# A two-stage attention and expert block: three full turns for the local and latent scores, six-operation roots, products in halves and a new interleaving

## The edit

The latent and the local scores of a batch share three turns of 512 columns in each bank; the five turns of before are gone, with the same matmuls and masks in other places. The products with V follow in three groups, the local ones of two turns only once both their turns are read. `rsqrt` has six operations where it had seven, and the maximum with a small constant ahead of it is left out in five stages (the one in both finishes among them). The finish takes the square of the hyperbolic tangent as the squared norm in place of two products. Each GpSimd product or sum over 128 x 512 is two over 128 x 256, with a signal for each half. `ORDER` is a new one for every engine.

```diff
     "PE": [
-        "AA*AAn*qqqq*******hhn**qqqqaanaaaaaaooohhqqqqaoaaaaaaanooohhqqqqaoaaaaaaNaooFFohhoaaaaaaaaooppppppnomqqq",
+        "AA*AAn*qqqq*******hhn*qqqqa*naaaaaaaooohhoaqqaaqaaqaaaoonohohqNqqqFFaaaaaaaaooppopoppphhmaaaaaaaamoomNnm",
 ...
+        turns = [[(0, 0, 0), (0, 1, 192), (1, 0, 320)], [(1, 1, 0), (3, 1, 128)], [(2, 0, 0), (2, 1, 192), (3, 0, 320)]]
+        turn_of = {(c, kt): (v, o) for v, turn in enumerate(turns) for c, kt, o in turn}
 ...
-            def lat(b):
-                qk = QK2[b % 2]
-                yield
-                take(quad, ("lat", b), act_lat.at(b, "p"))
-                pslot["pl", b] = pq.take(("pl", b), pe_lat.at(b, "pv"))
-                w.wait_ge(*rows[b % 2].at(b // 2))
-                for i, j, r, o in tiles():
-                    m = 128 - 128 * (j % 2)
-                    mm(psq[o, i, 0:256], unit(r), MLT[r, m:m + 256], True, False)
-                for ee in range(2):
-                    for i in range(4):
-                        r = slice(32 * i, 32 * i + 32)
-                        last = mm(psq[64 * ee:64 * ee + 64, i, 0:256], qk[r, ee, 1280:1344], qk[r, ee, 512:768], False, True)
-                last.then_inc(*pe_lat.mark(b, "sc"))
-                yield
-                take(po, ("pol", b), act_lat.at(b, "ot"))
-                if not b:
-                    w.wait_ge(*dve_late.at(0, "gv1"))
-                w.wait_ge(*act_lat.at(b, "p"))
-                p = PQ[pslot["pl", b][0]]
-                for ee in range(2):
-                    for i in range(4):
-                        last = mm(pso[32 * i:32 * i + 32, 256 * ee:256 * ee + 256], GV[:, ee, i, :], p[:, i, 0:256], True, True)
-                last.then_inc(*pe_lat.mark(b, "pv"))
-
             def loc(b):
                 qk = QK2[b % 2]
 
-                def scores(c):
-                    k, ee = c // 2, c % 2
-                    take(quad, ("lc", b, c), act_loc.at(b, f"p{c}"))
-                    for q0, n in ((0, 192), (192, 128)):
+                def scores(v):
+                    pslot["p2", b, v] = pq.take(("p2", b, v), pe_loc.at(b, "pv1" if v else "pv0"))
+                    take(quad, ("lc", b, v), act_loc.at(b, f"p{v}"))
+                    for c, kt, q0 in turns[v]:
+                        n = 128 if kt else 192
                         for i, j, r, o in tiles():
                             m = 96 - 32 * j
                             mm(psq[o, i, q0:q0 + n], unit(r), MK[r, m:m + n], q0 == 0, False)
-                    for o, ks_, qs in ((slice(0, 192), 0, slice(0, 192)), (slice(192, 320), 128, slice(128, 256))):
+                    if v == 1:
+                        for i, j, r, o in tiles():
+                            m = 128 - 128 * (j % 2)
+                            mm(psq[o, i, 256:512], unit(r), MLT[r, m:m + 256], False, False)
+                    for c, kt, o in turns[v]:
+                        k, ee = c // 2, c % 2
+                        k0, q0, n = 768 + 256 * k + 128 * kt, 256 * k + 128 * kt, 128 if kt else 192
                         for i in range(4):
                             r = slice(32 * i, 32 * i + 32)
-                            k0, q0 = 768 + 256 * k + ks_, 256 * k + qs.start
-                            last = mm(psq[:, i, o], qk[r, ee, k0:k0 + 128], qk[r, ee, q0:256 * k + qs.stop], False, True)
-                    last.then_inc(*pe_loc.mark(b, f"sc{c}"))
-
-                def values(c):
-                    if c % 2 == 0:
-                        take(po, ("pol", b, c // 2), act_loc.at(b, f"ot{c // 2}"))
-                    w.wait_ge(*act_loc.at(b, f"p{c}"))
+                            last = mm(psq[:, i, o:o + n], qk[r, ee, k0:k0 + 128], qk[r, ee, q0:q0 + n], False, True)
+                    if v == 1:
+                        for ee in range(2):
+                            for i in range(4):
+                                r = slice(32 * i, 32 * i + 32)
+                                last = mm(psq[64 * ee:64 * ee + 64, i, 256:512], qk[r, ee, 1280:1344], qk[r, ee, 512:768],
+                                          False, True)
+                    last.then_inc(*pe_loc.mark(b, f"sc{v}"))
+
+                def values(g):
+                    take(po, ("pol", b, g), act_loc.at(b, f"ot{g}"))
                     w.wait_ge(*act_proj.at(b, "v1"))
-                    p = PQ[pslot["p2", b, c][0]]
-                    base = 256 * (c % 2)
-                    for kt, o, s in ((0, slice(base, base + 192), slice(0, 192)),
-                                     (1, slice(base + 128, base + 256), slice(192, 320))):
-                        for i in range(4):
-                            last = mm(pso[32 * i:32 * i + 32, o], Vg2[:, kt, 4 * c + i, :], p[:, i, s], kt == 0, kt == 1)
-                    last.then_inc(*pe_loc.mark(b, f"pv{c}"))
-
-                for c in range(5):
-                    if c < 4:
-                        yield
-                        pslot["p2", b, c] = pq.take(("p2", b, c), pe_loc.at(b, f"pv{c}"))
-                        scores(c)
-                    if c:
-                        yield
-                        values(c - 1)
+                    w.wait_ge(*act_loc.at(b, "p2" if g else "p1"))
+                    for c in (2 * g, 2 * g + 1):
+                        base = 256 * (c % 2)
+                        for kt, o, n in ((0, base, 192), (1, base + 128, 128)):
+                            v, s = turn_of[c, kt]
+                            p = PQ[pslot["p2", b, v][0]]
+                            for i in range(4):
+                                last = mm(pso[32 * i:32 * i + 32, o:o + n], Vg2[:, kt, 4 * c + i, :], p[:, i, s:s + n],
+                                          kt == 0, kt == 1)
+                    last.then_inc(*pe_loc.mark(b, f"pv{g}"))
+
+                yield
+                w.wait_ge(*rows[b % 2].at(b // 2))
+                scores(0)
+                yield
+                scores(1)
+                yield
+                values(0)
+                yield
+                scores(2)
+                yield
+                take(po, ("pol", b, 2), act_loc.at(b, "otl"))
+                if not b:
+                    w.wait_ge(*dve_late.at(0, "gv1"))
+                p = PQ[pslot["p2", b, 1][0]]
+                for ee in range(2):
+                    for i in range(4):
+                        last = mm(pso[32 * i:32 * i + 32, 256 * ee:256 * ee + 256], GV[:, ee, i, :], p[:, i, 256:512], True, True)
+                last.then_inc(*pe_loc.mark(b, "pvl"))
+                yield
+                values(1)
 ...
             def rsqrt(x, y, a, b):
 
                 return [ts(y.bitcast(I32), x.bitcast(I32), -0.5, float(0x5F1FFFF9), ALU.mult, ALU.add),
-                        tt(a, y, y, ALU.mult), stt(b, a, -0.703952253, x, ALU.mult, ALU.mult),
-                        stt(y, b, 0.703952253 * 2.38924456, y, ALU.add, ALU.mult),
-                        tt(a, y, y, ALU.mult), stt(b, a, -0.5000001585, x, ALU.mult, ALU.mult),
-                        stt(y, b, 1.5000004755, y, ALU.add, ALU.mult)]
+                        stt(a, y, -0.8854092725, y, ALU.mult, ALU.mult), tt(a, a, x, ALU.mult),
+                        stt(b, a, 2.9626718683, a, ALU.add, ALU.mult), stt(b, b, 3.4810942830, a, ALU.add, ALU.mult),
+                        stt(y, b, 2.4527209474, y, ALU.add, ALU.mult)]
 
             def ada(_):
 ...
             def norm(b):
-                z, y, a, c_ = (smn[:, i, :] for i in (1, 2, 3, 4))
+                z, y, a, c_ = (smn[:, i, :] for i in (0, 2, 3, 4))
                 yield
                 if b:
                     w.wait_ge(*dve_qkv.at(b - 1, "w1"))
                 w.wait_ge(*act_norm.at(b, "ss1"))
-                yield from chain(dve_norm, b, ("z",), ts(z, smn[:, 0, :], EPS * EPS, None, ALU.max))
-                yield
                 yield from chain(dve_norm, b, rs("r"), *rsqrt(z, y, a, c_))
                 yield
                 yield from chain(dve_norm, b, ("y",), ts(y, y, CL, 1.0, ALU.mult, ALU.min))
 ...
-            def lat(b):
-                yield
-                slot, before = pslot["pl", b]
-                w.wait_ge(*pe_lat.at(b, "sc"))
-                if before:
-                    w.wait_ge(*before)
-                act(PQ[slot][:, :, 0:256], psq[:, :, 0:256], ACT.Exp, scale=0.25).then_inc(*act_lat.mark(b, "p"))
-                yield
-                w.wait_ge(*pe_lat.at(b, "pv"))
+            def loc(b):
+                s = act_loc
+
+                def exps(v):
+                    slot, before = pslot["p2", b, v]
+                    w.wait_ge(*pe_loc.at(b, f"sc{v}"))
+                    if before:
+                        w.wait_ge(*before)
+                    act(PQ[slot][:, :, :], psq[:, :, :], ACT.Exp, scale=0.25).then_inc(*s.mark(b, f"p{v}"))
+
+                def heads_out(g):
+                    w.wait_ge(*pe_loc.at(b, f"pv{g}"))
+                    if b:
+                        w.wait_ge(*pe_mix.at(b - 1, "ot1"))
```

(122 more changed lines are left out.)

147 lines of the change are left out of this document (66 added, 81 removed).

## The program it belongs to

```python
# 1. conditioned hyperbolic attention block ("cond")
xn = layer_norm(logmap0(x)); xm = expmap0(xn * (1 + sc_msa) + sh_msa)
q, k, v = to_heads(plin(xm, w_q, b_q)), ...          # plin(x, w, b) = expmap0(logmap0(x) @ w + b)
out_h = softmax(q k^T / 4) v                         # every query sees all 256 keys
x = mobius_add(x, expmap0(g_msa * logmap0(plin(from_heads(out_h), w_o, b_o))))
# the same again with shift, scale and gate of the mlp and two plin layers
# 2. local and latent attention ("attn") on that result
Q, K, V = x @ wq, x @ wk, x @ wv
local = softmax(mask(Q K^T / 4)) V                   # a key is seen by the 64 queries from it on
GQ = x @ wgq; GK, GV = pool16(x @ wgk), pool16(x @ wgv)
rem = softmax(lmask(GQ GK^T / 4)) GV                 # 8 latent heads, causal over the pooled rows
x = x0 + (sigmoid(Q.gl) * local + sigmoid(Q.gr) * (rem @ r_out_w)) @ w_out
# 3. modulated linear layer, then an expert layer
y = (x * ys) @ weight * d
h_e = relu(y @ Wi^T + (y @ A_e^T) @ B_e^T)           # 4 experts, rank 4, the top 2 weighted by the router
out = x + sum_e w_e * (h_e @ Wo^T)
```

## Baseline

| | before |
|---|---|
| time, median of 3 runs | 1297.46 us (1295.38 to 1297.75) |
| profiled execution: its own time, its span | 1293.05 us, 1291.3 us |
| TensorE matmul busy | 1175.1 us (91%), 13948 instructions |
| VectorE busy | 893.7 us (69%), 3586 instructions |
| ScalarE busy | 709.9 us (55%), 1461 instructions |
| GpSimd busy | 214.1 us (17%), 176 instructions |
| mean granted TensorE clock | 0.974 of full speed |
| chain that ended last | TensorE 76%, ScalarE 11%, VectorE 9%, issue 3%, DMA 1% |

### One profiled run, no edit

One profiled execution on the slowest core, in us unless ns is written; L12 is line 12 of the kernel. 1 busy time (PEld: TensorE's weight loads), 2 busy tenths in 40 slices (PEclk: granted clock), 3 DMA queues, 4 the chain that ended last, 5 costly groups with the idle time before them and its releaser, 6 DMA issues.

```text
span 1291.3 us, 34337 instructions
## 1 busy us (share of the span) xinstructions
PE 1175.1 (91%) x13948; PEld 825.3 (64%) x13948; DVE 893.7 (69%) x3586; ACT 709.9 (55%) x1461; POOL 214.1 (17%) x176
## 2 busy tenths in 40 slices
PE   6876678899999999999999999999999999999986
PEld 2444444565676676676766767666766677776764
DVE  6857779789887848778879667687767575252332
ACT  1456675777576656555677465655845544334221
POOL 2301111112022201220221101211021120110111
PEclk9988898999999999999999999999999999999998
DMA  9210100100001000001000010000000000000000
GB/s 316 83 66 13 37 10 18 43 10 28 11 26 39 15 30 23 18 22 31 26 27 26 3 43 3 18 14 18 15 11 22 11 23 18 11 11 19 19 9 9
DMA packets 27231, 38.52 MB, mean 30 GB/s; under 512 B 3488, under 2 KB 21280, under 8 KB 27072
## 3 DMA queue, kind: packets, MB, share of 16 engines
q1 hardware_dynamic: 25280, 34.29, 8.2%
q10 hardware_dynamic: 1792, 2.03, 0.5%
HBM read 31.62 MB, written 4.29 MB: 28 GB/s over the span
## 4 chain that ended last, share of the span: by engine, by line
PE 76%; ACT 11%; DVE 9%; issue 3%; DMA 1%; SPq 0%; POOL 0%; DVEq 0%; ACTq 0%
PE psg L435 47%; PE psq L435 16%; PE pso L435 7%; PE psg L438 5%; ACT PQ L1385 4%; ACT QK L1385 1%; DVE nm L927 1%; ACT JA L1396 1%; DVE TU L924 1%; ACT M L1385 1%; DMA R<-in_w_ada 1%; DVE JD L940 1%; DVE sf L921 0%; DVE ST L921 0%; ACT L1385 0%
## 5 line engine op out<-in xcount | busy, mean ns | idle before, releaser
L1385 ACT ACTIVATE PQ<-psq 128x1280 f32<-128x1280 f32 (+2 forms) x144 | 215.6, 1497 | 89.7 <-PE psq L435 89.1
L1749 POOL TENSOR_TENSOR R<-R,rhoT 128x512 f32<-128x512 f32 x64 | 82.2, 1285 | 380.2 <-ACT R L1385 380.2
L435 PE MATMUL psq<-QK 32*128 32x128 f32 (+5 forms) x3360 | 135.5, 304 | 0.0
L435 PE MATMUL psg<-zT,WiT 128*128 128x256 f32 x512 | 126.7, 391 | 3.5 <-DVE R L924 3.3
L435 PE MATMUL pso<-PQ,Vg 128*32 128x256 f32 (+2 forms) x2048 | 118.9, 351 | 8.9 <-ACT PQ L1385 8.6
L435 PE MATMUL psg<-WoT,R 128*128 128x256 f32 x512 | 118.6, 383 | 1.8 <-DVE R L924 1.8
L927 DVE TENSOR_REDUCE nm<-psq 128x16 f32<-128x2048 f32 (+1 forms) x48 | 92.9, 1935 | 31.5 <-PE psq L435 30.7
L435 PEld LDWEIGHTS psq<-QK 32*128 32x128 f32 (+2 forms) x3360 | 98.5, 164 | 23.3 <-issue 13.5
L435 PEld LDWEIGHTS psg<-zT,WiT 128*128 128x128 f32 x512 | 94.6, 195 | 19.8 <-DVE R L924 5.0
L435 PEld LDWEIGHTS psg<-WoT,R 128*128 128x128 f32 x512 | 94.3, 190 | 17.5 <-issue 3.5
L1385 ACT ACTIVATE R<-psg 128x512 f32<-128x512 f32 x64 | 38.1, 596 | 114.3 <-PE psg L435 114.3
(11 more groups left out here) (224 smaller groups left out, 2309.6 us busy)
## 6 DMA issues: line engine op xcount, KB each, us to landing
bcB<-ada_rows SPq DMA_DIRECT2D x16, 384.0 KB, 3.4
bcA<-ada_rows SPq DMA_DIRECT2D x15, 384.0 KB, 3.4
X<-in_x SPq DMA_DIRECT2D x16, 256.0 KB, 3.1
XR<-in_x SPq DMA_DIRECT2D x16, 256.0 KB, 2.8
out<-XR SPq DMA_DIRECT2D x16, 256.0 KB, 2.1
QK<-NMT SPq DMA_DIRECT2D x128, 3.0 KB
WiT<-in_WiT SPq DMA_DIRECT2D x1, 1024.0 KB, 5.2
WoT<-in_WoT SPq DMA_DIRECT2D x1, 1024.0 KB, 8.2
```

The lines of the kernel that those rows point to most:

```text
L435: return e.matmul(o, lhsT, rhs, start=start, stop=stop, skip_group_check=True)
L1385: return e.activation(o, i, func, **kw)
L1749: e.tensor_tensor(R4, R4, rhoT[:, :].unsqueeze(1).broadcast_to([128, 2, 256]), ALU.mult).then_inc(*pool_moe.mark(b, f"r{f}"))
```

## Timing with the edit

New time over old: 0.9647, so faster.

The kernel takes 1250.79 us (median of 4 runs, 1248.74 to 1251.35) where it took 1296.42 us before (4 runs). The ratio is 0.9647, with a 95% interval of 0.9628 to 0.9666. The gain is 45.6 us, and I had forecast about 10.

A forecast was written before the change was run, and what follows sets the result against it. From 200 us to the last stretch the kernel was taken as bound by TensorE, with only idle time to win. 1297.5 - 4 (waits for the exponential) - 7 (head) gave about 1287 us, range 1270 to 1303 us.

The forecast's parts named there:

- The three turns save two of nine waits, 4 us: Steady part: two of nine turns with an exponential per batch go, so 2/9 of 19 us of TensorE waits, about 4 us.
- the waits that I had counted on: Steady part: TensorE waits 13.7 us for the exponential before refilling score banks and 5.3 us before the products with V.
- VectorE's 42 us are off the path outside the head: Whole run: VectorE's 42 us are otherwise off the path; in the head about 15 small operations go per batch, 2.6 us.
- GpSimd's halves save 0.6 us in four stages, in the head: Head, chain of norm, attention and finish: halves let the next step start about 0.6 us sooner in each of four stages.
- What can be won is idle time, and the head gives 7 us: Matmul time mostly stays; about 39 us idle between 200 and 1200 us; head counted at 7 of about 10 us.
- a danger: Steady part: new order cannot fill the gap, 1 us per batch more idle, about 1310 us; slower by over 0.2%: 0.16.
- turns that shut the first attention out: Local scores hold both exponential slots from second turn until last product, shutting out first attention; about 1310 us if head wins nothing.

## Looking back

### Why the prediction was wrong: the direction held, the size and its reasons did not

**The main cause.** The gain of 3.5% is one of several parts that win only together. The new order with its three turns takes away waits of TensorE for ScalarE's exponentials, but with the old roots and whole products TensorE then waits more for the chains of small VectorE operations and of GpSimd's products; the shorter roots and the halved products make just these chains shorter. With three turns and the new order but the old roots and whole products the kernel took 1294.35 us, a ratio of 1.0002 to the kernel before. Adding the short roots gave 0.9839, adding the halves 0.9812, adding both 0.9647. The two gains add up: 0.0163 and 0.0190 make 0.0353, and 0.0355 was measured. Without the new order and the three turns the same roots and halves gave 0.9964, 5 us in place of 46. The order is the largest single part: with all the new work, and the order strings alone changed, the kernel took 1313.94 us in the old order, in the better of its two forms, and 1250.79 in the new one, 1.0163 against 0.9647, about 65 us. That is more than the whole gain, since the new work in the old order was a loss of 20 us. With the three turns but the old roots and whole products the same exchange of orders took it from 1334.68 to 1294.35 us.

**How the traces show it.** Summing all rows of TensorE's waits by what ended them gives this:

| kernel | exponentials (ScalarE `PQ`) | VectorE and GpSimd | others |
|---|---|---|---|
| before | 38.6 us | 41.4 us | 31.2 us |
| three turns and new order only | 23.3 us | 53.7 us | 39.0 us |
| the changed kernel | 20.3 us | 31.8 us | 30.7 us |
| roots and halves in the old order | 37.6 us | 41.2 us | 31.5 us |

The second row trades 15.3 us of waits for the exponentials against 12.3 us for VectorE and GpSimd and 7.8 us for the others. The third row gets back what the second had given up to VectorE, GpSimd and the others. In the last row VectorE was busy for 38.5 us less, and TensorE's waits hardly moved. That profile is of an execution of 1296.19 us, 5 us above its kernel's median, and the one before of 1293.05 us, 3 us below its own, so the table can't show where the 5 us of gain lie; it shows that nothing near 40 us was taken from the waits. The chain that ended last says the same as the table: VectorE and GpSimd have 9% of it before, 29% with the order and the turns only, and 11% in the changed kernel.

**"The three turns save two of nine waits, 4 us": wrong.** Counting turns took the waits as equal and the rest as fixed. In the new order the waits that I had counted on, 19.0 us between 200 and 1200 us, fell to 6.9 us, 12 in place of 4; with the old roots and whole products they were 8.6 us. But in the old order they rose to 24.3 us, and the turns alone made the kernel slower, 1334.68 us. Part of this was one copy of the latent output that stood late in ScalarE's order: with all the new work, moving that copy alone went from 1330.99 to 1313.94 us, ratios of 1.0266 and 1.0163 or 13 us, and TensorE's wait for it from 20.0 to 7.9 us. The rest is the turns' own: with short roots and halves the old order took 1290.81 us with five turns and 1313.94 with three, ratios of 0.9964 and 1.0163. Fewer turns hold both slots for the exponentials and the score banks for longer, and an order made for five turns has no work in the right places to fill that; this reading of those last 23 to 26 us comes from the code and was not isolated.

**"VectorE's 42 us are off the path outside the head": right for the old order only.** The chain before had 9% of VectorE, and there the shorter roots gave 0.9956, 6 us, near the few I had counted. In the new order they gave 21 us, and not in the head alone: putting the long roots back raised TensorE's idle time from 52.7 to 59.4 us in the first 300 us, and from 19.7 to 30.0 between 300 and 1150 us. I read the path from a profile of the old order and applied it to a kernel with another one.

**"GpSimd's halves save 0.6 us in four stages, in the head": mis-sized.** In the old order they added nothing to the short roots (0.9964 with both, 0.9956 with the roots alone). In the new order they were worth 25 us. Whole products raised the idle time from 52.7 to 58.5 us in the first 300 us and from 19.7 to 32.2 us between 300 and 1150.

**"What can be won is idle time, and the head gives 7 us": in part right.** Idle time did make 28.1 of the 45.6 us. But the head, the first 200 us, gave only 3.6 us of it, and 20.0 us went between 200 and 1200 us. I had put the idle time there at about 39 us; TensorE is busy for 953.8 of these 1000 us before, so it is 46.2, and 26.2 after. I had left out that busy time falls too, by 16.3 us: at most about 6 us of it by the clock, an estimate from the mean granted clock of two executions (0.974 and 0.978), and 4 us by the local scores' products of 192 columns, which were shorter in every kernel with three turns.

**"The new order" had no term in the sum.** That was the failing step: I let the order count only as a danger, at nothing in the sum, and so took VectorE and GpSimd as off the path under any order. The runs showed about 65 us for the order with all the new work, and 21 and 25 us for roots and halves under it, where under the old order both together gave 5. The danger was real: the three turns in the old order took 1313.94 us at best, and I had named 1310 for turns that shut the first attention out, though no run shows that this was the way of it. The new order removed it. That the forecast had the direction right is luck in part: without the new order the work that it added up was a loss.

**What stays open.** How much the three turns are worth under an order made for five turns together with short roots and halves isn't known: the only kernel with five turns in the new order had all the old work and took 1354.21 us, and its turns were crowded by hand. Orders with letters put in or taken out by hand may also fit their work worse than one made for it, so the 21 and 25 us hold for this order and may hold some of that misfit. This bears on the main cause too: the 1294.35 us of order and turns without roots and halves come from such an order, and so do the 1290.81 us of roots and halves without them. No order was made anew for either, so how much of the gain of the whole over its parts is the work and how much the fit of the order isn't known.

### What to carry to other kernels

In a kernel whose engines follow fixed interleavings, as this one, a saving on an engine off the path may be worth little until the order is made anew, and a new order may be worth nothing without the saving: here 0.9964 and 1.0002 apart, 0.9647 together. So a change to the work shouldn't be judged in the old order alone, nor the path of a new order read from the old profile. When two changes are measured, run all four combinations: two rows of waits that trade places (15.3 us less for ScalarE, 12.3 us more for VectorE and GpSimd) show where the next saving may count.

### What the runs showed of the hardware

The place of a single 0.6 us copy in ScalarE's order, once per batch, was worth 13 us over 16 batches (ratios of 1.0266 and 1.0163 to the kernel before, 1330.99 and 1313.94 us).

Small VectorE operations cost mostly a fixed time: tensor with tensor took 195 ns for 128 x 2, 295 ns for 128 x 102 and 684 ns for 128 x 512 before, which is about 1 ns per column on top of some 190 ns. So leaving one out saves more than making it smaller: with 265 small operations less VectorE was busy for 33.6 to 50.3 us less in the three pairs of kernels that differ by nothing else, 0.13 to 0.19 us for each. The Trainium skill (VectorE: DVE Perf Modes, section on the TRN2 errata) says that operations from SBUF pay a fixed cost per instruction; these rows agree. The groups of the kernel before:

```profile
L921 DVE TENSOR_TENSOR sf<-sf 128x2 f32<-128x2 f32 x224 | 43.5, 195 | 5.3 <-ACT sf L1385 2.4 <-issue 0.2
...
L921 DVE TENSOR_TENSOR U<-U,hf 128x512 f32<-128x512 f32 x32 | 21.9, 684 | 0.0
...
L921 DVE TENSOR_TENSOR ha<-hy 128x102 f32<-128x102 f32 x32 | 9.5, 295 | 0.3
```

A GpSimd product over 128 x 512 took 1285 ns and one over 128 x 256 took 729 ns, so halving costs 2 x 729 - 1285 = 173 ns of its time, and in all 24 us more busy time on GpSimd. In the new order it was still a gain, of 25 us; that this is because what follows may start on the first half is read from the code.

TensorE's mean granted clock was lower where it was idle longer, though not strictly: 0.978 in the changed kernel with 88.1 us idle, 0.974 before with 116.2, and 0.951 in the kernel with the old work in the new order, with 1361.2 - 1200.3 = 160.9 us idle, but 0.971 both with 115.5 us (short roots and halves in the old order) and with 137.4 us (all the new work in the old order, the copy early). Executions of one kernel differ as much: with short roots and halves in the old order they took 1287.15 us at a mean granted clock of 0.977 and 1296.19 us at 0.971. So a difference of some us between two profiles can go with the clock and with no change of the kernel.
